# A four-layer kernel whose third layer brings shifted half-rows by DMA in place of a TensorE matmul

## The chip, the core and the metric

The kernel runs on one core of a Trainium2 chip. TensorE (PE in the rows; its weight loads are PEld), VectorE (DVE), ScalarE (ACT) and GpSimd (POOL) each work through a list of instructions of their own, strictly in order. They wait for one another on semaphores. SyncE (SP) issues DMA transfers in the same way. The metric is the time of one execution on the device, in microseconds. The kernel before takes 2806.49 us (median of three runs, 2805.9 to 2806.66).

## The reference, cut to what matters

Four layers follow one another on 16 sequences of 256 tokens of width 128. Each normalises its input, runs an attention and a feed-forward part on it and adds both. The feed-forward part of the third layer is itself a transformer with two sublayers (`DEPTH = 2`), and each sublayer shifts half of the features by one token, twice:

```python
def shift_token(t):
    t1, t2 = jnp.split(t, 2, axis=-1)
    t2 = jnp.pad(t2, ((0, 0), (1, 0), (0, 0)))[:, :-1]
    return jnp.concatenate([t1, t2], axis=-1)

def _layer(x, wqkv, qs, ksc, wo, lg, lb, w1, b1, w2, b2):
    h = shift_token(x)
    q, k, v = jnp.split(h @ wqkv, 3, axis=-1)
    ...                                   # l2norm, rotary, local attention in windows of 64
    x = x + o @ wo
    h = shift_token(x)
    mu = h.mean(-1, keepdims=True)
    var = h.var(-1, keepdims=True)
    h = (h - mu) / jnp.sqrt(var + 1e-05) * lg + lb
    a, g = jnp.split(h @ w1 + b1, 2, axis=-1)
    return x + (a * jax.nn.gelu(g, approximate=False)) @ w2 + b2
```

The change concerns the second shift and the layer norm behind it. A token is a partition, so the shift moves data by one partition: token p of a chunk of 128 needs features 64 to 127 of token p-1, and token 0 of the second chunk needs those of token 127 of the first.

## The kernel before, in words

One sequence at a time is a *batch*: two chunks (`NC = 2`) of 128 tokens on the partitions. The third layer (`layer2` in the code) is pipelined over batches. A *round* has 24 *steps*. In each step PE, ACT and DVE do one piece of attention (the "wide" attention of the layer, or a pair of heads of the local attention of a sublayer), and beside it the *items* that the table `BESIDE` names for that step. `rounds` writes the program of each engine out as 19 pieces: one ahead, rounds 0 to 15 for the sixteen batches, and two more ("last" and "after") in which only late items are left. In a full round four batches are in work: statistics of the next, sublayer 0's attention and wide attention of one, sublayer 0's feed-forward and sublayer 1's attention of the one before, and sublayer 1's feed-forward of the one before that. Sublayer 0's feed-forward stands in rounds 1 to 16 and that of sublayer 1 in rounds 2 to 17. Rounds 1 to 15 hold wide attention beside them.

The order of everything is thus fixed by the table and by the order of the helpers in a step: `scores`, `maxima`, `weighted`, `turned`, then the items on PE; `maxima` (L276, L277), `queries_less_maxima` (L2222), `normalised`, then the items on DVE.

What the items around the change do, with their lines:

- `out l`: PE multiplies the attention of sublayer `l` by its output weights (L1962), DVE adds it to the running value `xl` (L2316). `out 0` stands in step 23, `out 1` in step 3.
- `shift l`: PE multiplies the upper half of the features by a constant matrix `shift2` that moves each row by one partition, in three matmuls (L1970 to L1972). DVE copies the lower half from `xl` (L2320) and the upper half from PE's bank (L2321) into `hs` (named `w_rot` in the rows), and computes mean and variance: two `bn_stats` (L144), a small memset, two `bn_aggr` (L147), one addition (L149). POOL raises the variance to the power -1/2 (L154).
- `apply l`: DVE subtracts the mean and multiplies, one instruction for each chunk (L159).
- `normed l`: PE transposes (L1758), DVE scales (L2331).
- `qk l i`: PE projects queries or keys (L1939), ACT squares them (L2107, tile `l_sq`), DVE rotates them in five instructions (L2304 to L2311) and one small one (L2312); POOL finishes them.
- `up`, `down`: the feed-forward.

Results of PE's items pass through a ring `G` of two PSUM banks in the order of the table; PE fills a bank only when its reader has taken the item two places earlier. The scores of a step use ring `A`, which DVE gives back in `maxima` of the step before. So PE can run ahead of DVE by less than a step.

SP, in this layer, issues two transfers for each sublayer and batch (L1739, L1740, tile `l_v_half`): they move value rows by 64 partitions.

```python
    0: [('wide_o', 1), ('shift', 0)],
    1: [('apply', 0), ('o', 1, 0), ('wide_o', 0)],
    2: [('normed', 0), ('qk', 0, 0), ('o', 1, 1)],
    3: [('qk', 0, 1), ('out', 1)],
    4: [('qk', 0, 2), ('wide_out',)],
    5: [('shift', 1), ('qk_t', 0, 0)],
```

Of the kernel before, what the change touches and what calls it, by code (L numbers as in the profile page):

```python
# [16 lines left out]
P = 128  # L17
# [1012 lines left out]
def layer1(nc, g, B, experts, xbuf, ybuf):  # L1030
# [462 lines left out]
GATHER_AT = (("xnT", ), ("wide_q", ))  # L1493
NO_BANK = ("stats", "norm", "apply", "hand")

# [112 lines left out]
def layer2(nc, g, B, ybuf):  # L1608
# [3 lines left out]
    with ExitStack() as ctx:  # L1612
        def sb(name, shape, dt=FP32):
            return ctx.enter_context(nc.sbuf_tensor("l2_" + name, shape, dt))
# [41 lines left out]
        st2 = Names()  # L1656
        st2.stats, st2.mv, st2.pad = sb("stats2", [P, NC, 6]), sb("mean_var2", [P, NC, 2]), sb("norm_pad2", [1, 1])
        st2.var, st2.rstd = sb("var2", [P, NC]), sb("rstd2", [P, NC])
# [70 lines left out]
        @block.sync  # L1729
        def _(sp):  # L1730
            g.issue_last_loads(sp)

            def one(rd):
                for t in range(STEPS):
                    for x in beside(rd, t):
                        if x[0] == "v" and x[2] == NC - 1:
                            l = x[1]
                            G.wait_taken(sp, rd, x)
                            sp.dma_start(v2_half[l][LD:P, :, :, :], v2[l][0:LD, :, :, :]).then_inc(half_ready[l], 16)  # L1739
                            sp.dma_start(v2_half[l][0:LD, 1, :, :], v2[l][LD:P, 0, :, :]).then_inc(half_ready[l], 16)  # L1740

            rounds(sp, one)
            for l in range(DEPTH):
                sp.wait_ge(half_ready[l], 32 * B)

        @block.tensor
        def _(pe):
# [6 lines left out]
            def one(rd):  # L1754
# [124 lines left out]
                def do(item):  # L1879
# [78 lines left out]
                    elif name == "out":  # L1958
# [185 lines left out]
        def _(dve):  # L2144
            g.wait_consts(dve)
            g.wait_layer(dve, 2)
            for l in range(DEPTH):
                dve.tensor_tensor(tables[:, l, :, :].rearrange("p i (c d) -> p i c d", c=NC),
                                  w["rot2"][:, :, :].rearrange("p i (c d) -> p i c d", c=NC),
                                  w["scale_rows2"][:, l, :, :].unsqueeze(2).to_broadcast([P, 4, NC, LD]), ALU.mult)  # L2150
                dve.memset(hT[l][:, 0:1], 0.0)
            dve.memset(vs[:, :, :, DH:SLOT], 0.0)
            dve.memset(tops[:, :, :, :, :], 0.0)
# [10 lines left out]
            def one(rd):  # L2164
# [6 lines left out]
                for l, of in ((0, "front"), (1, "tail")):  # L2171
                    if of in KINDS[rd[0]]:
                        chain["ln", l] = Chain(dve, ln_chain[l], batch(rd, of), NORM_STEPS(NC))

# [69 lines left out]
                def do(item):  # L2244
# [72 lines left out]
                    elif name == "shift":  # L2317
                        l = of[0]
                        b = G.read(dve, rd, item)
                        dve.tensor_copy(hs[:, :, 0:D // 2], xl[l][:, :, 0:D // 2])  # L2320
                        G.took(dve.tensor_copy(hs[:, :, D // 2:D], chunks(b[:, 0:D])), rd, item)  # L2321
                        G.wait_taken(dve, rd, item)
                        norm_stats(dve, chain["ln", l], hs, st2, NC).then_inc(var2_ready[l], 1)
                    elif name == "apply":
                        l = of[0]
                        dve.wait_ge(rstd2_ready[l], n + 1)
                        norm_apply(dve, hs, hs, st2, NC).then_inc(hn_ready[l], 1)
                    elif name == "normed":
# [473 lines left out]
def load_lists(B):  # L2802
# [161 lines left out]
def shape_constants(tokens):  # L2964
# [134 lines left out]
```

## Time and profile before

| what | value |
|---|---|
| time, median of three runs | 2806.49 us |
| time of the profiled execution | 2805.18 us |
| its span, first to last instruction | 2803.4 us |
| PE busy | 2430.5 us, 87% |
| DVE busy | 2010.8 us, 72% |
| ACT busy | 1678.8 us, 60% |
| POOL busy | 789.9 us, 28% |
| mean granted clock of TensorE | 0.951 |

The third layer fills the stretch from about 667 to 2200 us of the span. Its rounds repeat almost to the hundredth of a microsecond, so one round can stand for the others; the rows below are of a round that begins at 1299.60 us with the scores of step 0. Busy shares over the whole span mix four layers and, within a round, steps with different limits. What a piece of work costs is read at its place: which engine has no gap there, and which one waits for it. In a timeline the bracket behind a row gives the idle time ahead of it and what ended it; a row without a bracket followed the one before at once. A row on a stretch gives its bounds and length, then the busy time and number of instructions of PE, PEld, DVE, ACT and POOL in this order, TensorE's granted clock, the DMA share and GB/s.

### The profile page before, as it was taken

Reading aid. Unit: us, or ns where it says so; the run is one execution under the profiler, and the core shown is the slowest. Engines: PE = TensorE matmul, PEld = TensorE weight load, DVE = VectorE, ACT = ScalarE, POOL = GpSimd, SP = SyncE. Lnnn points to the kernel's source line nnn. Section 1 sums busy time; section 2 is a strip of 40 time slices with the busy share of each in tenths; the row PEclk is TensorE's granted clock in tenths of the full one; section 3 lists DMA queues with packets and bytes.
Section 4 is the critical chain, followed back from the end, with each engine's and each line's share of the span. In section 5 each row is a group of like instructions: output and inputs, shape, how many; then the busy total and the mean of one; then the engine's idle time right before and its main releaser. Section 6 shows DMA issues by size and latency. Waiting matters only on the chain. (4 is left out here: it accounts for less than half of the span.)

```text
span 2803.4 us, 76487 instructions
## 1 busy us (share of the span) xinstructions
PE 2430.5 (87%) x30232; PEld 1818.9 (65%) x30232; DVE 2010.8 (72%) x5914; ACT 1678.8 (60%) x3663; POOL 789.9 (28%) x820
## 2 busy tenths in 40 slices
PE   6858899997889999999999999999997668999964
PEld 6745677774556666566666666666655548999943
DVE  5556544444678777877788777877784599999988
ACT  3334555553465556555555556555653498999997
POOL 3325200002233232313232233322231172111167
PEclk9959999997999999999999999999997688999997
DMA  7101354552000000000000000000000015666511
GB/s 214 39 14 41 107 157 152 152 157 89 11 17 14 5 17 18 16 4 17 17 17 5 15 17 17 15 4 13 14 13 7 1 50 171 204 196 200 186 43 51
DMA packets 104304, 175.16 MB, mean 62 GB/s; under 512 B 16272, under 2 KB 73744, under 8 KB 103824
## 3 DMA queue, kind: packets, MB, share of 16 engines
q1 hardware_dynamic: 94608, 153.20, 18.3%
q0 software_dynamic: 8192, 16.79, 2.1%
q8 instruction: 245, 4.01, 0.6%
q14 instruction: 107, 0.88, 0.1%
q10 hardware_dynamic: 1152, 0.27, 0.0%
HBM read 130.50 MB, written 26.74 MB: 56 GB/s over the span
## 5 line engine op out<-in xcount | busy, mean ns | idle before, releaser
L2015 POOL TENSOR_TENSOR l_rinv<-l_ssm,w_neg_half 128x8 f32<-128x8 f32 x128 | 210.2, 1642 | 563.1 <-DVE l_ssm L2312 563.0
L257 PE MATMUL bank<-l_kT,l_qT 32*128 32x128 f32 (+1 forms) x3072 | 356.4, 351 | 8.4 <-DVE l_qm L1382 6.9
L2046 ACT ACTIVATE l_probsT<-bank 128x768 f32<-128x768 f32 x256 | 208.0, 812 | 248.9 <-PE bank L257 248.7
L257 PE MATMUL bank<-l_qm,l_kT 32*128 32x128 f32 (+1 forms) x3072 | 352.9, 348 | 0.0
L276 DVE TENSOR_REDUCE l_tops<-bank 128x2 f32<-128x256 f32 (+1 forms) x384 | 196.3, 511 | 123.2 <-PE bank L257 120.7
L2724 DVE RECIPROCAL l_rden<-l_den 128x256 f32<-128x256 f32 x128 | 223.9, 1749 | 29.1 <-ACT l_den L2635 28.4
L893 POOL DMA_INDIRECT back<-sorted_y,pos x128 | 125.1, 978 | 381.7 <-DMA sorted_y<-l_y_tile 350.8
L277 DVE TENSOR_REDUCE l_tops<-bank 128x2 f32<-128x512 f32 (+1 forms) x384 | 228.1, 594 | 0.0
L257 PEld LDWEIGHTS bank<-l_kT,l_qT 32*128 32x128 f32 x3072 | 206.8, 191 | 17.0 <-DVE l_qm L1382 8.9
L2181 DVE TENSOR_REDUCE l_negmax<-bank 128x4 f32<-128x512 f32 x128 | 88.4, 691 | 163.6 <-PE bank L1778 163.2
L257 PEld LDWEIGHTS bank<-l_qm,l_kT 32*128 32x128 f32 x3072 | 204.6, 189 | 0.1
L245 PEld LDWEIGHTS bank<-masks 32*128 32x128 bf16 x6144 | 77.1, 93 | 169.5 <-DVE l_tops L277 131.1
L154 POOL TENSOR_TENSOR l_rstd<-l_var,w_neg_half 128x2 f32<-128x2 f32 (+1 forms) x56 | 42.6, 760 | 512.0 <-DVE l_var L149 497.8
L1301 ACT ACTIVATE l_probsT<-bank 128x768 f32<-128x768 f32 x128 | 103.7, 810 | 132.6 <-PE bank L257 132.6
L245 PE MATMUL bank<-masks 32*128 32x64 bf16 x6144 | 128.9, 192 | 56.5 <-DVE l_tops L277 51.6
L268 PE MATMUL bank<-l_probsT,l_vs 128*32 128x256 f32 (+1 forms) x3072 | 165.4, 333 | 0.5 <-ACT l_probsT L1301 0.5
L2070 ACT ACTIVATE l_probs<-bank,l_negmax 128x128 f32<-128x128 f32 x512 | 146.5, 381 | 26.3 <-DVE l_negmax L2181 26.3
L2561 POOL TENSOR_TENSOR l_attnT<-l_q_feat,l_rden 128x256 f32<-128x256 f32 x104 | 77.1, 742 | 300.7 <-DVE l_rden L2724 295.0
L886 POOL DMA_INDIRECT sorted_x<-l_xn,pos x128 | 123.9, 968 | 126.5 <-DVE pos L1023 55.2
L1939 PE MATMUL bank<-w_qkv,l_hT 128*128 128x512 f32 x256 | 141.2, 635 | 2.6 <-DVE l_hidT L2337 1.0
L268 PEld LDWEIGHTS bank<-l_probsT,l_vs 128*32 128x32 f32 x3072 | 80.3, 109 | 92.9 <-issue 59.3
L2053 ACT ACTIVATE l_probs2T<-bank 128x512 f32<-128x512 f32 x128 | 77.3, 604 | 105.6 <-PE bank L1832 105.6
(354 smaller groups left out, 6838.4 us busy)
## 6 DMA issues: line engine op xcount, KB each, us to landing
l_expert<-in_experts SPq DMA_DIRECT2D x72, 768.0 KB, 4.2
l_expert<-in_experts SPq DMA_DIRECT2D x72, 578.0 KB, 3.5
l_x_tile<-sorted_x SPq DMA_DIRECT2D x144, 64.0 KB, 4.1
sorted_y<-l_y_tile SPq DMA_DIRECT2D x144, 64.0 KB, 3.7
l_v_half<-l_v SPq DMA_DIRECT2D x32, 264.0 KB, 3.2
sorted_x<-x_all SPq DMA_DIRECT2D x18, 256.0 KB, 4.0
l_v_half<-l_v SPq DMA_DIRECT2D x32, 132.0 KB, 3.1
l_x<-in_x SPq DMA_DIRECT2D x8, 256.0 KB, 5.0
```

Of the source, the lines that this page charges most:

```text
L245: pe.matmul(diagonal(bank)[:, :, m * SLOT:(m + 1) * SLOT], mask[rows, m, :], g.eyes[rows, :, :], start=(m == 0), stop=False, skip_group_ch ...
L257: lasts.append(pe.matmul(bank[:, at:at + n * P], lhs[:, c * P:(c + 1) * P], rhs[:, x0 * P:(x0 + n) * P], start=False, stop=(i == 1), skip_ ...
L268: last = pe.matmul(bank[SLOT * j:SLOT * (j + 1), x0 * P:(x0 + n) * P], vs[:, c, h, :], pt[:, j, at:at + n * P], start=(i == 1), stop=(i == ...
L276: dve.tensor_reduce(tops[:, 0, :], two[:, :, 0:s], AX.X, ALU.max)
L277: return dve.tensor_reduce(tops[:, 1, :], two[:, :, s:AW], AX.X, ALU.max)
L886: pool.indirect_dma_start(xbuf, bass.IndirectOffsetOnAxis(q.pos[:, k, c:c + 1], 0), q.xn[:, c, :], None).then_inc(sent, 16)
L893: pool.indirect_dma_start(q.back[:, c % GB, k, :], None, ybuf, bass.IndirectOffsetOnAxis(q.pos[:, k, c:c + 1], 0)).then_inc(gathered[c % G ...
L1939: G.filled(pe.matmul(b[:, :], hT[l][:, c * P:(c + 1) * P], w["qkv2"][:, l, (i // 2) * INNER:(i // 2 + 1) * INNER], start=True, stop=True), ...
L2015: pool.tensor_tensor(rinv[:, i, :], ssm[:, i, :], g.neg_half[:, 0:LH], ALU.pow).then_inc(rinv_ready[l], 1)
L2046: Bt.took(act.activation(probsT[:, (j // 2) % 2, 2 * (j % 2):2 * (j % 2) + 2, :], two[:, :, 0:AW], ACT.Exp), rd, use)
L2070: last = act.activation(probs2[:, p % 2, i, c, :], two[:, i, c * P:(c + 1) * P], ACT.Exp, bias=negmax2[:, p % 2, i, c:c + 1])
L2724: dve.reciprocal(rden[:, n % 3, :], den[:, n % 2, :]).then_inc(rden_ready, 1)
```

## The change

Neither PE nor PSUM takes part in the second shift any more. When `out l` has been added, SP issues two transfers from `xl` into a small buffer `hx[l]`: the upper half of rows 0 to 126 goes to partitions 1 to 127, and row 127 of the first chunk to partition 0 of the second. DVE waits for both, takes statistics over the two halves apart (four `bn_stats` of 64 elements), joins them in `bn_aggr`, and `apply` normalises each half of each chunk by its own instruction (four). The three matmuls, the two copies and the matrix `shift2` go. Sublayer 0's `shift`, `apply` and `normed` move from steps 0, 1 and 2 to steps 2, 3 and 4; `shift 1` stays in step 5. Two lines of the table, and the code:

```diff
-    2: [('normed', 0), ('qk', 0, 0), ('o', 1, 1)],
+    2: [('qk', 0, 0), ('o', 1, 1), ('shift', 0)],
...
+                        elif x[0] == "out":
+                            l, half = x[1], D // 2
+                            rows = xl[l]
+                            G.wait_taken(sp, rd, x)
+                            sp.dma_start(hx[l][1:P, :, :], rows[0:P - 1, :, half:D]).then_inc(shift_landed[l], 16)
+                            sp.dma_start(hx[l][0:1, 1, :], rows[P - 1:P, 0, half:D]).then_inc(shift_landed[l], 16)
...
-                        b = G.fill(pe, rd, item, [("out", 1)] if of[0] == 1 else [])
-                        pe.matmul(b[:, 0:D // 2], w["shift2"][:, 0, :], x[:, 0, D // 2:D], start=True, stop=True)
-                        pe.matmul(b[:, D // 2:D], w["shift2"][:, 0, :], x[:, 1, D // 2:D], start=True, stop=False)
-                        G.filled(pe.matmul(b[:, D // 2:D], w["shift2"][:, 1, :], x[:, 0, D // 2:D], start=False, stop=True),
-                                 rd, item)
...
-                        b = G.read(dve, rd, item)
-                        dve.tensor_copy(hs[:, :, 0:D // 2], xl[l][:, :, 0:D // 2])
-                        G.took(dve.tensor_copy(hs[:, :, D // 2:D], chunks(b[:, 0:D])), rd, item)
-                        G.wait_taken(dve, rd, item)
-                        norm_stats(dve, chain["ln", l], hs, st2, NC).then_inc(var2_ready[l], 1)
+                        x, ch, half = xl[l], chain["ln", l], D // 2
+                        dve.wait_ge(shift_landed[l], 32 * (n + 1))
+                        for c in range(NC):
+                            ch.mark(dve.bn_stats(st2.stats[:, c, 0, :], x[:, c, 0:half]))
+                        for c in range(NC):
+                            m = ch.mark(dve.bn_stats(st2.stats[:, c, 1, :], hx[l][:, c, :]))
+                        ch.hold(m, st2.pad[:, :])
+                        for c in range(NC):
+                            m = ch.mark(dve.bn_aggr(st2.mv[:, c, :], st2.stats[:, c, :, :].rearrange("p a b -> p (a b)")))
+                        ch.wait(m)
+                        dve.tensor_scalar(st2.var[:, :], st2.mv[:, :, 1], LN_EPS, None, ALU.add).then_inc(var2_ready[l], 1)
...
-                        norm_apply(dve, hs, hs, st2, NC).then_inc(hn_ready[l], 1)
+                        for c in range(NC):
+                            mean, rstd = st2.mv[:, c, 0:1], st2.rstd[:, c:c + 1]
+                            dve.tensor_scalar(hs[:, c, 0:half], x[:, c, 0:half], mean, rstd, ALU.subtract, ALU.mult)
+                            last = dve.tensor_scalar(hs[:, c, half:D], hx[l][:, c, :], mean, rstd, ALU.subtract, ALU.mult)
+                        last.then_inc(hn_ready[l], 1)
```

On DVE, at the start of a full round of the kernel before, the statistics of sublayer 0 (L2320 to L149) stand between the copy of step 0 (L2275) and the maxima of step 1 (L276, L277):

```order
L2275 COPY w_scale_rows<-bank 128x256
L2320 COPY w_rot<-l_xl 128x2x64
L2321 COPY w_rot<-bank 128x2x64
L144 BN_STATS l_stats<-w_rot 128x6 x2
L59 MEMSET l_norm_pad 1x1
L147 BN_AGGR l_mean_var<-l_stats 128x2 x2
L149 TENSOR_SCALAR l_var<-l_mean_var 128x2
L276 TENSOR_REDUCE l_tops<-bank 128x2
```

On DVE, in step 2 of the same round of the changed kernel, they follow the last instructions of `qk 0 0` and stand ahead of the maxima of step 3:

```order
L2313 TENSOR_TENSOR l_qk_raw<-l_qk_raw,l_rot 128x512
L2314 TENSOR_SCALAR l_ssm<-l_ss 128x8
L2324 BN_STATS l_stats<-l_xl 128x6 x2
L2326 BN_STATS l_stats<-l_hx 128x6 x2
L59 MEMSET l_norm_pad 1x1
L2329 BN_AGGR l_mean_var<-l_stats 128x2 x2
L2331 TENSOR_SCALAR l_var<-l_mean_var 128x2
L276 TENSOR_REDUCE l_tops<-bank 128x2
```

The copies are gone, and six instructions moved behind `qk 0 0`. On DVE, at the end of step 3 of the changed kernel, `apply 0` follows the addition of `out 1` and stands ahead of the maxima of step 4:

```order
L2314 TENSOR_SCALAR l_ssm<-l_ss 128x8
L2318 TENSOR_TENSOR l_xl<-l_xl,bank 128x256
L2338 TENSOR_SCALAR w_rot<-l_xl,l_mean_var,l_rstd 128x64
L2339 TENSOR_SCALAR w_rot<-l_hx,l_mean_var,l_rstd 128x64
L2338 TENSOR_SCALAR w_rot<-l_xl,l_mean_var,l_rstd 128x64
L2339 TENSOR_SCALAR w_rot<-l_hx,l_mean_var,l_rstd 128x64
L276 TENSOR_REDUCE l_tops<-bank 128x2
```

Before, two instructions of 128 elements stood in step 1. On SP, in a full round of the changed kernel, the new transfers follow those of the values (l_v_half); their shape is that of the destination:

```order
L1741 DMA l_v_half<-l_v_0 64x1056
L1742 DMA l_v_half<-l_v_0 64x528
L1741 DMA l_v_half<-l_v_1 64x1056
L1742 DMA l_v_half<-l_v_1 64x528
L1747 DMA l_hx<-l_xl 127x2x64
L1748 DMA l_hx<-l_xl 1x16x4
```

Four transfers of a round became eight (two pairs into `l_hx`), and the transfer of one row stands there as 16 pieces of four elements.

## Rows read from the trace of the kernel before

**Rows 1.** Page, part 1: engine, busy us (share of span) x instructions.
```profile
PE 2430.5 (87%) x30232; PEld 1818.9 (65%) x30232; DVE 2010.8 (72%) x5914; ACT 1678.8 (60%) x3663; POOL 789.9 (28%) x820
```

**Rows 2.** Two stretches: us, busy us (x count) of each engine, clock, DMA.
```profile
1299.60:1307.50 7.90, 7.83 (x105) 5.69 (x104) 7.00 (x26) 1.19 (x2) 0.72 (x1) 1.00 0.00 0
1307.50:1320.30 12.80, 11.16 (x157) 7.59 (x156) 12.49 (x30) 5.30 (x9) 6.56 (x5) 1.00 0.01 3
```

**Rows 3.** Timeline of DVE: start us, us, line, operation, count [idle before <-releaser].
```profile
1302.70 0.23 DVE L2320 COPY w_rot<-l_xl 128x128 f32<-128x128 f32 x1
...
1303.16 0.49 DVE L144 BATCH_NORM_STATS2 l_stats<-w_rot 128x6 f32<-128x128 f32 x2
...
1304.05 0.42 DVE L276 TENSOR_REDUCE l_tops<-bank 128x2 f32<-128x256 f32 x1
...
1305.59 0.59 DVE L159 TENSOR_SCALAR w_rot<-w_rot,l_mean_var,l_rstd 128x128 f32<-128x128 f32 x2
1306.10 0.42 DVE L2275 COPY w_scale_rows<-bank 128x256 f32<-128x256 f32 x1
...
1307.69 0.55 DVE L2331 TENSOR_SCALAR w_rot<-bank,w_ln 128x256 f32<-128x256 f32 x1
1308.44 0.42 DVE L2304 TENSOR_TENSOR l_rot<-bank,l_tables 128x256 f32<-128x256 f32 x1 [0.20 <-ACT l_sq L2107]
...
1314.68 0.41 DVE L2316 TENSOR_TENSOR l_xl<-l_xl,bank 128x256 f32<-128x256 f32 x1
...
1319.26 0.42 DVE L276 TENSOR_REDUCE l_tops<-bank 128x2 f32<-128x256 f32 x1
...
1320.19 0.22 DVE L2320 COPY w_rot<-l_xl 128x128 f32<-128x128 f32 x1
```

**Rows 4.** Timeline of PE, same round and columns.
```profile
1301.89 0.33 PE L1970 MATMUL bank<-l_xl,w_shift 128*128 128x64 f32 x2
...
1302.60 0.29 PE L245 MATMUL bank<-masks 32*128 32x64 bf16 x8
...
1306.35 0.38 PE L1758 MATMUL bank<-w_ident,w_rot 128*128 128x128 f32 x2
1306.58 1.12 PE L1939 MATMUL bank<-w_qkv,l_hT 128*128 128x512 f32 x2
...
1320.34 0.30 PE L245 MATMUL bank<-masks 32*128 32x64 bf16 x16 [0.22 <-DVE l_tops L277]
```

**Rows 5.** Timeline of POOL, same round and columns.
```profile
1312.98 1.04 POOL L2018 TENSOR_TENSOR l_qk_raw<-l_qk_raw,l_rinv 128x512 f32<-128x512 f32 x1
...
1321.96 0.69 POOL L154 TENSOR_TENSOR l_rstd<-l_var,w_neg_half 128x2 f32<-128x2 f32 x1
```

**Rows 6.** DVE groups, 936 to 2000 us: line, shapes, xcount | busy, mean ns | idle.
```profile
L159 DVE TENSOR_SCALAR w_rot<-w_rot,l_mean_var,l_rstd 128x128 f32<-128x128 f32 x48 | 14.3, 341 | 0.0
...
L144 DVE BATCH_NORM_STATS2 l_stats<-w_rot 128x6 f32<-128x128 f32 x48 | 11.7, 285 | 0.8
...
L2320 DVE COPY w_rot<-l_xl 128x128 f32<-128x128 f32 x24 | 5.4, 223 | 0.7
...
L2285 DVE COPY l_xl<-l_xl 128x256 f32<-128x256 f32 x12 | 3.5, 294 | 1.2
```

**Rows 7.** DMA issues of the whole span: KB each, median us to landing.
```profile
w_ones<-in_ones SPq DMA_DIRECT2D x1, 64.0 KB, 2.1
```

**Rows 8.** All transfers into `l_v_half`.
```profile
DMA to landing us min/median/max: 2.9/3.2/4.7
```

**Rows 9.** DMA queues, 1.5 to 2.9 us: packets, MB, share of 16 engines.
```profile
q10 hardware_dynamic: 161, 0.03, 11.2%
```

**Rows 10.** DMA queues, 2801.9 to 2803.3 us, same columns.
```profile
q1 hardware_dynamic: 272, 0.13, 32.0%
```

**Rows 11.** Timeline of DVE at the third layer's end.
```profile
2185.38 0.42 DVE L2316 TENSOR_TENSOR l_xl<-l_xl,bank 128x256 f32<-128x256 f32 x1 [3.49 <-PE bank L1962]
...
2187.23 0.49 DVE L144 BATCH_NORM_STATS2 l_stats<-w_rot 128x6 f32<-128x128 f32 x2
```

More of the change, by code:

```diff
@@ L1464 @@
 BESIDE = {
-    0: [('wide_o', 1), ('shift', 0)],
-    1: [('apply', 0), ('o', 1, 0), ('wide_o', 0)],
-    2: [('normed', 0), ('qk', 0, 0), ('o', 1, 1)],
-    3: [('qk', 0, 1), ('out', 1)],
-    4: [('qk', 0, 2), ('wide_out',)],
-    5: [('shift', 1), ('qk_t', 0, 0)],
+    0: [('wide_o', 1)],
+    1: [('o', 1, 0), ('wide_o', 0)],
+    2: [('qk', 0, 0), ('o', 1, 1), ('shift', 0)],
+    3: [('qk', 0, 1), ('out', 1), ('apply', 0)],
+    4: [('qk', 0, 2), ('wide_out',), ('normed', 0)],
+    5: [('qk_t', 0, 0), ('shift', 1)],
     6: [('qk_t', 0, 1), ('qk_t', 0, 2), ('apply', 1)],
@@ L1493 @@
 GATHER_AT = (("xnT", ), ("wide_q", ))
-NO_BANK = ("stats", "norm", "apply", "hand")
+NO_BANK = ("stats", "norm", "apply", "hand", "shift")
 def stream(item):
@@ L1656, in layer2 @@
         st2 = Names()
-        st2.stats, st2.mv, st2.pad = sb("stats2", [P, NC, 6]), sb("mean_var2", [P, NC, 2]), sb("norm_pad2", [1, 1])
+        st2.stats, st2.mv, st2.pad = sb("stats2", [P, NC, 2, 6]), sb("mean_var2", [P, NC, 2]), sb("norm_pad2", [1, 1])
         st2.var, st2.rstd = sb("var2", [P, NC]), sb("rstd2", [P, NC])
@@ L1685, in layer2 @@
         half_ready = [sem(f"half_ready{l}") for l in range(DEPTH)]
+        shift_landed = [sem(f"shift_landed{l}") for l in range(DEPTH)]
+        hx = [sb(f"hx{l}", [P, NC, D // 2]) for l in range(DEPTH)]
         hand_ready = sem("hand_ready")
@@ L1744, in _ @@
                 sp.wait_ge(half_ready[l], 32 * B)
+                sp.wait_ge(shift_landed[l], 32 * B)
         @block.tensor
@@ L2151, in _ @@
                 dve.memset(hT[l][:, 0:1], 0.0)
+                dve.memset(hx[l][0:1, 0, :], 0.0)
             dve.memset(vs[:, :, :, DH:SLOT], 0.0)
@@ L2172, in one @@
                     if of in KINDS[rd[0]]:
-                        chain["ln", l] = Chain(dve, ln_chain[l], batch(rd, of), NORM_STEPS(NC))
+                        chain["ln", l] = Chain(dve, ln_chain[l], batch(rd, of), 3 * NC)
                 def maxima(t):
@@ L2318, in do @@
                         l = of[0]
-                        b = G.read(dve, rd, item)
-                        dve.tensor_copy(hs[:, :, 0:D // 2], xl[l][:, :, 0:D // 2])
-                        G.took(dve.tensor_copy(hs[:, :, D // 2:D], chunks(b[:, 0:D])), rd, item)
-                        G.wait_taken(dve, rd, item)
-                        norm_stats(dve, chain["ln", l], hs, st2, NC).then_inc(var2_ready[l], 1)
+                        x, ch, half = xl[l], chain["ln", l], D // 2
[9 more added lines that the diff above has]
+                        dve.tensor_scalar(st2.var[:, :], st2.mv[:, :, 1], LN_EPS, None, ALU.add).then_inc(var2_ready[l], 1)
                     elif name == "apply":
                         l = of[0]
+                        x, half = xl[l], D // 2
                         dve.wait_ge(rstd2_ready[l], n + 1)
-                        norm_apply(dve, hs, hs, st2, NC).then_inc(hn_ready[l], 1)
+                        for c in range(NC):
[3 more added lines that the diff above has]
+                        last.then_inc(hn_ready[l], 1)
                     elif name == "normed":
@@ L2818, in load_lists @@
         "q2": (2, [P, NT * P]), "k2": (2, [P, NT * P]), "v2w": (2, [P, D]), "f2": (2, [P, NH]), "bf2": (2, [P, NH]),
-        "out2": (2, [P, WAYS, D]), "shift2": (2, [P, 2, P]),
+        "out2": (2, [P, WAYS, D]),
         "tri2": (2, [P, P]), "tri_back2": (2, [P, P]), "ones2": (2, [P, P]),
```

6 lines of the change are left out of this document (1 added, 5 removed).

## The prediction

> **What bounds the kernel now.** I read the page's busy shares first: PE 87%, DVE 72% [rows 1]. By these alone PE is the bound, and three matmuls less would be a gain. They are averages over four layers, so the second view was busy time in two stretches of one round [rows 2]. In the 7.90 us from the start of step 0, PE is busy 7.83 us and DVE 7.00 us: PE sets the pace. In the next 12.80 us, up to the maxima of step 5, PE is busy 11.16 us and DVE 12.49 us: DVE sets it. The two timelines say it instruction by instruction. On DVE the only gap between 1302.70 and 1320.19 is the 0.20 us that it waits for ACT's squares ahead of `qk 0 0` at 1308.44 [rows 3]. At 1320.34 PE starts the scores of step 6 after having waited for DVE's maxima (0.22 us) [rows 4]. So the round's path runs over PE up to the projection of `qk 0 0` at 1306.58, from there by way of ACT's squares to DVE at 1308.44, over DVE to the maxima of step 5 (1319.26), and back to PE at 1320.34.
>
> The change moves DVE work from the first stretch, where DVE has slack, into the second, where it has none. That is the argument; the rest is its price.
>
> **The change, part by part: one full round.** I follow the path just named, from the start of step 0 to the end of the maxima of step 5.
>
> *PE's part gets shorter.* The three shift matmuls take PE from 1301.89 to 1302.60, 0.71 us; `normed 0`, now in step 4, no longer stands ahead of `qk 0 0`, from 1306.35 to 1306.58, 0.23 us [rows 4]. The projection comes 0.94 us sooner, and with it DVE's work on it: 1308.44 becomes 1307.50. DVE has less to do before that point, so it waits there for the squares instead of working: what it sheds in steps 0 and 1 (the copies 0.46 us, 1302.70 to 1303.16; the statistics; `apply 0`) buys nothing beyond the 0.94.
>
> *DVE's part gets longer by three things.*
> - The statistics of sublayer 0 now stand behind `qk 0 0`. Without the copies they ran from 1303.16 to 1304.05, 0.89 us [rows 3]. Two `bn_stats` of 128 elements become four of 64. One takes 285 ns and the second follows about 0.20 us after the first (0.49 less 0.285) [rows 3, 6]; if a half takes half of that nothing is added, if it takes as long 0.41 us is. I take the middle, 0.20: 1.09 us, bounds 0.89 and 1.30.
> - `apply 0` now stands in step 3. Its two instructions held DVE from 1305.59 to 1306.10, 0.51 us, 0.255 each [rows 3]. Four of half the width cost between 0.51 and 1.02. The nearest slope is that of a copy from SBUF to SBUF: 223 ns at 128 elements, 294 ns at 256, so 64 elements are worth about 0.035 us [rows 6]. That gives 4 x 0.22 = 0.88 us.
> - `normed 0` on DVE moves from step 2 to step 4: 0.55 us, of which some 0.08 overlaps with its neighbour, as the two L159 rows do (1305.59 + 0.59 against 1306.10) [rows 3]. I take 0.47, bounds 0.47 and 0.55.
>
> Sum: -0.94 + 1.09 + 0.88 + 0.47 = **+1.50 us** for a round; bounds +0.93 and +1.93. After this point both kernels have the same work in the same order, except that `shift 1` loses its copies and gains two `bn_stats`, and `apply 1` gains two instructions (0.46 less against 0.20 + 0.37 more, bounds 0 and 0.41 + 0.51); there PE's own list from 1320.34 on is as long as DVE's, so I count it at nothing. The next PE wait hides too: `normed 0` will stand on PE behind `wide_out` and find its bank only when DVE has read `qk 0 2`. It then has to transpose and do the scores of step 5 while DVE finishes that item, adds `wide_out` and scales; I expect no gap on DVE from it.
>
> On POOL the power -1/2 of sublayer 0 now stands behind its two instructions for `qk 0 0`, of which the second ended at 1314.02, 0.94 sooner in the new order; with 0.69 for the power it is done at 1313.8 [rows 5], and `apply 0` wants it at 1315.2: hidden.
>
> Sublayer 0's feed-forward stands beside wide attention in rounds 1 to 15: 15 x 1.50 = 22.5 us. The shift matmuls of sublayer 1 (step 5, the same three, another 0.71 us on PE) lie where PE waits for DVE 2 us later; their removal is worth nothing.
>
> *The transfers.* DVE waits for both transfers ahead of `shift`, and behind it in its list stand the maxima for which PE waits. On SP nothing else is due between these transfers and those of the values, half a round later. When do they land? SP gets going when `out l` has been added (I take 0.1 us for that, an estimate). The trace has no transfer of this shape. From below, the shortest of the transfers into `l_v_half` landed after 2.9 us, the median after 3.2 [rows 8]. [...] If one of the 16 DMA engines carries all 254 packets of 256 B, each has its price: 161 packets of 186 B on average took 11.2% of 16 x 1.4 us, 15.6 ns each [rows 9]; 272 packets of 478 B took 32.0%, 26.4 ns each [rows 10]; in between, 256 B is 18 ns. 254 x 18 ns is 4.6 us (4.0 to 6.7). A 64 KB transfer over all engines landed after 2.1 us [rows 7], of which its own 8 packets per engine are 0.2. So 1.9 + 4.6 = 6.5 us, at most 8.6. [...]
>
> [...]
>
> For sublayer 0 the transfer starts at the end of a round and is wanted 10 us later: hidden at either price. For sublayer 1, `out 1` is added at 1314.68, in the new order 0.15 later (-0.94 + 1.09), until 1315.24; the data land at 1315.34 + 6.5 = 1321.84. DVE arrives at `shift 1` at 1320.19 + 1.50 = 1321.69. The wait is 0.15 us: 14 rounds, 2.1 us. The bounds are none, and 1324.1 against 1322.1, 2.0 us or 28 us in all.
>
> *The end of the layer.* In the last round nothing stands beside the chain. `out 1` is added until 2185.80, statistics began at 2187.23 [rows 11]; now they begin at 2185.90 + 6.5 = 2192.4: 5.2 later, and 0.57 for the divided instructions, 5.8 us (1.6 at a landing of 2.9). The round before it has the same exposure partly covered: between nothing and 5.8, I take 3.
>
> Sum: 22.5 + 2.1 + 5.8 + 3 = 33.4 us. The profiled execution took 2805.18 us, so 2838.6; the median of the runs shown lies 1.3 us above it: **2840 us**. Adding up the lower bounds gives 15 x 0.93 + 1.6 = 15.6 us, 2822; the upper ones 29 + 28 + 16 = 73 us, 2880.
>
> **The rivals.**
>
> *All sixteen engines carry the transfer.* Then it lands in about 3 us, nothing waits in the full rounds, and the end costs 1.6 + 0.57 + some 0.5: 22.5 + 2.7 = 25 us, **2831 us**. For it: this layer's transfers in the trace land after 2.9 to 4.7 us [rows 8]. [...]
>
> *PE is the bound throughout.* Then each removed matmul counts where it stood: 0.71 us in 15 rounds and 0.71 in 14, 20.6 us, less some 5 us at the end: **2791 us**, faster. For it: PE is busy 87% to DVE's 72%. It decides from the point at which DVE's added 2.44 us (1.09 + 0.88 + 0.47) fit into gaps of DVE between 1307.5 and 1320.3; there are 0.31 us of them [rows 2].
>
> *The loss is made good later in the round.* DVE has real gaps only after 1326, waiting for ACT and PE; if work held up there is caught up, only the end remains: **2810 us**, no change that can be told (within 0.2%, 5.6 us). Against it: PE's list restarts from DVE's maxima at 1320.34, and all that follows hangs on it.
>
> **How the numbers follow.** The forecast has 0.58, sixteen engines 0.19, PE as the bound 0.14, a loss made good 0.09. Measurement can tell about 0.2% from no change. Slower is 0.58 + 0.19 = 0.77, same 0.09, faster 0.14. The range, 2808 to 2876, takes in the first rival, most of the third and nearly the upper bound; left out are PE as the bound and the last few microseconds of the packets' price. The likeliest case alone spans 2822 to 2880.
>
> **What would show it.** DVE's gap ahead of `qk 0 0` (0.20 now) grows to some 0.7 us, and new gaps appear ahead of the maxima of steps 1 and 2. PE's transposes of `normed 0` wait about 2 us for DVE's `l_qk_raw`. Transfers into `l_hx` land after 6 to 7 us, and DVE waits a little ahead of the `bn_stats` of sublayer 1. DVE has no gap from `qk 0 0` to the maxima of step 5, and a round takes 1.5 us more. The forecast is wrong if DVE shows gaps between those two, or if the half-width instructions cost half; and it is too low if DVE waits microseconds for `l_hx`.

## The result: 1.6% slower

The changed kernel takes 2850.64 us (median of 8 runs, 2844.75 to 2852.4), the kernel before, on the same chip, 2805.75 us (8 runs). The ratio is 1.0158, with a 95% interval of 1.0147 to 1.0169: 45 us lost, where 33.4 were forecast. The profiled execution took 2851.96 us.

The page of the changed kernel, part 1, answers to [rows 1]:

```profile
PE 2416.8 (85%) x30040; PEld 1801.6 (63%) x30040; DVE 2014.5 (71%) x5980; ACT 1681.2 (59%) x3663; POOL 791.4 (28%) x820
```

PE has 192 matmuls and 13.7 us less to do, DVE 66 instructions and 3.7 us more. No engine's sum explains 45 us, so the time must lie in waits.

**One round, step by step.** The timeline of DVE in a round of the changed kernel, with the columns of [rows 3]. The round begins with the addition of `out 0`. In the round of [rows 3] the same addition is

```profile
1299.70 0.42 DVE L2316 TENSOR_TENSOR l_xl<-l_xl,bank 128x256 f32<-128x256 f32 x1 [1.70 <-PE bank L1962]
```

and in the changed kernel:

```profile
943.55 0.42 DVE L2318 TENSOR_TENSOR l_xl<-l_xl,bank 128x256 f32<-128x256 f32 x1 [1.71 <-PE bank L1972]
...
946.91 0.43 DVE L276 TENSOR_REDUCE l_tops<-bank 128x2 f32<-128x256 f32 x1 [0.42 <-PE bank L257]
...
949.29 0.43 DVE L276 TENSOR_REDUCE l_tops<-bank 128x2 f32<-128x256 f32 x1 [0.41 <-PE bank L257]
...
951.21 0.42 DVE L2306 TENSOR_TENSOR l_rot<-bank,l_tables 128x256 f32<-128x256 f32 x1 [0.56 <-ACT l_sq L2108]
...
953.86 0.34 DVE L2324 BATCH_NORM_STATS2 l_stats<-l_xl 128x6 f32<-128x64 f32 x2
...
954.89 0.42 DVE L276 TENSOR_REDUCE l_tops<-bank 128x2 f32<-128x256 f32 x1
...
958.80 0.31 DVE L2338 TENSOR_SCALAR w_rot<-l_xl,l_mean_var,l_rstd 128x64 f32<-128x64 f32 x1
...
959.69 0.42 DVE L276 TENSOR_REDUCE l_tops<-bank 128x2 f32<-128x256 f32 x1
...
963.93 0.54 DVE L2344 TENSOR_SCALAR w_rot<-bank,w_ln 128x256 f32<-128x256 f32 x1
964.39 0.42 DVE L276 TENSOR_REDUCE l_tops<-bank 128x2 f32<-128x256 f32 x1
...
965.32 0.35 DVE L2324 BATCH_NORM_STATS2 l_stats<-l_xl 128x6 f32<-128x64 f32 x2
```

The gaps are where they were forecast: 0.42 and 0.41 us ahead of the maxima of steps 1 and 2, 0.56 ahead of `qk 0 0` (some 0.7 was forecast), and none from there to the maxima of step 5. `qk 0 0` comes 7.66 us after the addition, where [rows 3] has 8.74: 1.08 sooner. Statistics take 1.03 (953.86 to 954.89), `apply 0` 0.89, `normed 0` 0.46. The maxima of step 5 stand 20.84 us after the addition, before 19.56: **+1.28 us**. DVE does not wait for the transfer: the last row, of sublayer 1's statistics, has no bracket.

This round takes 92.41 us from one addition of `out 0` to the next, before it was 90.92: +1.48 or 1.49. The 0.20 between 1.28 and 1.48 come in step 8. PE waits there three times for a bank, 1.12, 0.38 and 0.39 us, where the kernel before waited 1.02, 0.29 and 0.29. The two kernels' first rows of that step:

```profile
1329.71 0.70 PE L1980 MATMUL bank<-w_rot,w_up 128*128 128x256 f32 x2 [1.02 <-DVE l_hidT L2337]
```
```profile
974.94 0.67 PE L1981 MATMUL bank<-w_rot,w_up 128*128 128x256 f32 x2 [1.12 <-DVE l_hidT L2350]
```

**Rounds of other lengths.** Only five of the 13 rounds that are alike (849.94 to 2062.07 us) take 92.4; one takes 93.05, six take 93.60 to 93.88, one 94.99. The timeline of PE in that longest one, around `normed 0`, with the columns of [rows 4]:

```profile
1238.00 1.16 PE L1939 MATMUL bank<-w_out,w_scale_rows 128*128 128x128 f32 x8 [0.59 <-DVE l_xl L2318]
1241.51 0.66 PE L1768 MATMUL bank<-w_ident,w_rot 128*128 128x128 f32 x2 [2.35 <-DVE l_qk_raw L2308]
...
1242.88 0.64 PE L257 MATMUL bank<-l_kT,l_qT 32*128 32x256 f32 x2
```

and in the round shown above, where the wait is the same and the matmuls are not:

```profile
962.45 0.41 PE L1768 MATMUL bank<-w_ident,w_rot 128*128 128x128 f32 x2 [2.35 <-DVE l_qk_raw L2308]
...
963.22 0.38 PE L257 MATMUL bank<-l_kT,l_qT 32*128 32x256 f32 x2
```

The stretches of these two rounds behind the wait, with the columns of [rows 2]:

```profile
961.50:968.00 6.50, 5.29 (x114) 3.72 (x118) 6.39 (x21) 2.99 (x5) 3.38 (x3) 1.00 0.05 11
...
1241.50:1248.20 6.70, 6.69 (x87) 3.97 (x88) 4.01 (x16) 1.79 (x3) 3.38 (x3) 0.52 0.03 7
```

In the second the granted clock is 0.52, and the same matmuls take 0.64 us in place of 0.38. PE is then busy for the whole stretch while DVE, which had no gap in the other round, works 4.01 of 6.70 us. In this round DVE's maxima once wait 2.1 us for PE. In the kernel before the clock in the stretches of [rows 2] is 1.00, and PE's longest wait from step 0 to step 6 is 0.68 us.

**The end of the layer** answers to [rows 11]:

```profile
2223.26 0.42 DVE L2318 TENSOR_TENSOR l_xl<-l_xl,bank 128x256 f32<-128x256 f32 x1 [3.49 <-PE bank L1972]
2229.36 0.35 DVE L2324 BATCH_NORM_STATS2 l_stats<-l_xl 128x6 f32<-128x64 f32 x2 [5.69 <-DMA l_hx<-l_xl]
```

The data land 5.7 us after the addition. In the whole run DVE waits for `l_hx` three times, 11.3 us in all: this one, 2.26 and 3.33 us in the last rounds.

**Where 46.8 us of the two profiled executions lie** (spans 2850.15 and 2803.38): 1.6 ahead of the first addition of `out 0`; 35.4 in the fifteen rounds behind it; 5.5 from the last addition of `out 0` to the last addition of the layer (`down 1`); 4.2 behind that, in the fourth layer. The last additions of the layer, before and after:

```profile
2198.79 0.42 DVE L2344 TENSOR_TENSOR l_xl<-l_xl,bank 128x256 f32<-128x256 f32 x1 [1.70 <-PE bank L1988]
```
```profile
2241.34 0.42 DVE L2357 TENSOR_TENSOR l_xl<-l_xl,bank 128x256 f32<-128x256 f32 x1 [1.70 <-PE bank L1989]
```

The first and the last of the four parts are not shown to be effects of the change: in the eleven traces of this case the first addition of `out 0` stands between 754.6 and 761.1 us, and the part behind the layer takes 604.6 to 608.8 us, though the code there is the same in all. Of the 35.4, 15 x 1.48 = 22.2 are the price of fifteen rounds that keep the clock (22.5 was forecast). The seven long ones of the 13 like rounds together hold some 10.1 us beyond that. The round ahead of these is 3.55 longer; its clock was at 0.50 to 0.83 in several stretches, where before it fell in one. The round behind them is 2.45 longer, also with a fall.

### The profile page after: what moved, and what is told of

It is laid out like the page before. It is cut to its first block and busy times, and to the rows that moved or that the text cites. A ratio compares the mean times of both kernels' runs of the same rounds, so it can differ in the third digit from the quotient of the medians.

```text
span 2850.2 us, 76245 instructions
## 1 busy us (share of the span) xinstructions
PE 2416.8 (85%) x30040; PEld 1801.6 (63%) x30040; DVE 2014.5 (71%) x5980; ACT 1681.2 (59%) x3663; POOL 791.4 (28%) x820
## 5 line engine op out<-in xcount | busy, mean ns | idle before, releaser
L276 DVE TENSOR_REDUCE l_tops<-bank 128x2 f32<-128x256 f32 (+1 forms) x384 | 196.8, 512 | 147.6 <-PE bank L257 145.2
L277 DVE TENSOR_REDUCE l_tops<-bank 128x2 f32<-128x512 f32 (+1 forms) x384 | 228.2, 594 | 0.0
L1949 PE MATMUL bank<-w_qkv,l_hT 128*128 128x512 f32 x256 | 141.3, 636 | 13.7 <-DVE l_qk_raw L2308 11.7
L2108 ACT ACTIVATE l_sq<-bank 128x512 f32<-128x512 f32 x128 | 76.3, 596 | 109.6 <-PE bank L1949 109.6
L2019 POOL TENSOR_TENSOR l_qk_raw<-l_qk_raw,l_rinv 128x512 f32<-128x512 f32 x128 | 137.1, 1071 | 10.0
```

What stands on the lines that cost most here:

```text
L276: dve.tensor_reduce(tops[:, 0, :], two[:, :, 0:s], AX.X, ALU.max)
L277: return dve.tensor_reduce(tops[:, 1, :], two[:, :, s:AW], AX.X, ALU.max)
L1949: G.filled(pe.matmul(b[:, :], hT[l][:, c * P:(c + 1) * P], w["qkv2"][:, l, (i // 2) * INNER:(i // 2 + 1) * INNER], start=True, stop=True), ...
L2019: pool.tensor_tensor(heads, heads, rinv[:, i, :].unsqueeze(2).to_broadcast([P, LH, LD]), ALU.mult).then_inc(qkn_ready[l], 1)
```

## The experiments

The theory after the result: (1) the work moved behind `qk 0 0` costs some 1.5 us a round; (2) PE's wait ahead of `normed 0` lets the granted clock fall, which costs 1.2 us in each round in which it does; (3) the slow transfer costs at the end only. Rivals: the transfers themselves make the long rounds; the half-width instructions, not their place, are what costs; the long rounds have nothing to do with PE's idleness.

All kernels in one table. "Round" is the shortest of the 13 like rounds, "long" counts those more than 0.7 us above it, "wait" is PE's longest from step 0 to step 6 of a round, with the least and the most where rounds differ. The last three columns are each from one profiled execution.

| kernel | ratio to before (95%) | round, us | long | wait, us |
|---|---|---|---|---|
| before | 1 | 90.92 | 0 | 0.68 |
| after | 1.0158 (1.0147 to 1.0169) | 92.41 | 7 | 2.35 |
| steps only | 1.0166 (1.0149 to 1.0183) | 93.12 | 11 | 1.80 to 1.91 |
| faster transfers | 1.0132 (1.0115 to 1.0148) | 92.37 | 11 | 2.35 |
| faster transfers, old steps | 1.0136 (1.0119 to 1.0153) | 92.36 | 8 | 1.60 to 2.13 |
| wait filled | 1.0107 (1.0090 to 1.0124) | 92.35 | 0 | 0.74 |
| wait half filled | 1.0103 (1.0085 to 1.0121) | 92.37 | 0 | 1.46 |
| `normed 0` in step 5 | 1.0084 (1.0065 to 1.0103) | 92.13 | 0 | 0.76 |
| before, `normed 0` in step 5 | 1.0046 (1.0030 to 1.0061) | 91.35 | 6 | 0.89 to 1.09 |
| whole rows | 0.9982 (0.9971 to 0.9993) | 90.38 | 0 | 0.77 |
| whole rows, `normed 0` in step 4 | 1.0062 (1.0044 to 1.0080) | 90.62 | 11 | 1.97 |

### PE's wait filled with work

```diff
-                        for c in range(NC):
+                        for c in [c for again in range(3) for c in range(NC)]:
                             for y in range(WAYS):
                                 last = pe.matmul(b[:, c * P:(c + 1) * P], oT[:, y, c * P:(c + 1) * P], w["out2"][:, y, :],
```

> The changed kernel with the four matmuls of wide_out done three times over (the same result), so that PE works for 2.3 us of the 2.35 us that it waited ahead of normed 0. Theory (that wait is what lets the granted clock fall): no fall behind normed 0, all rounds 92.4 us, 12 us less than the changed kernel: about 2839. Rival (the fall comes from something else, or the long rounds have another cause): as the changed kernel, 2851, or longer by the added matmuls where they do not fit, 2 to 10 us more.

Measured: 2834.68 us, 14 us less than the changed kernel by the ratios (1.0158 less 1.0107); in the two traces the fifteen rounds are 11.7 us shorter. PE's timeline, and the stretch behind the wait:

```profile
1231.12 2.94 PE L1939 MATMUL bank<-w_out,w_scale_rows 128*128 128x128 f32 x24 [0.60 <-DVE l_xl L2318]
1234.62 0.41 PE L1768 MATMUL bank<-w_ident,w_rot 128*128 128x128 f32 x2 [0.56 <-DVE l_qk_raw L2308]
...
1234.60:1241.30 6.70, 6.41 (x138) 4.41 (x142) 6.55 (x25) 3.73 (x7) 3.37 (x3) 1.00 0.03 7
```

Sixteen more matmuls in the rows, a wait of 0.56 us instead of 2.35, a clock of 1.00, and no long round among the 13. Work that nobody uses makes the kernel faster, so the wait's harm is not the time PE stands idle but the clock behind it. The shortest round is unchanged (92.35): in these rounds the added matmuls remove the falls and nothing else.

### Half of it

As above with `range(2)`.

> The changed kernel with the matmuls of wide_out done twice in place of three times: PE's wait ahead of normed 0 is 1.2 to 1.5 us, between the 2.35 of the changed kernel (8 of 14 rounds with a fall) and the 0.56 of the run with the wait filled (none). Theory (the longer the wait, the likelier the fall): fewer falls than in the changed kernel, 2835 to 2845. Rival (any wait behind this item does it, or the added matmuls themselves took the falls away by another way): as many falls as in the changed kernel, about 2850.

Measured: 2835.18 us, no long round:

```profile
1238.79 0.41 PE L1768 MATMUL bank<-w_ident,w_rot 128*128 128x128 f32 x2 [1.46 <-DVE l_qk_raw L2308]
```

The number I gave was met, at its lower end, and fewer falls too, though none at all was more than I expected.

### The steps without the transfers

The kernel before, whose table gets the six lines of the changed kernel:

```diff
-    0: [('wide_o', 1), ('shift', 0)],
-    1: [('apply', 0), ('o', 1, 0), ('wide_o', 0)],
-    2: [('normed', 0), ('qk', 0, 0), ('o', 1, 1)],
...
+    2: [('qk', 0, 0), ('o', 1, 1), ('shift', 0)],
+    3: [('qk', 0, 1), ('out', 1), ('apply', 0)],
+    4: [('qk', 0, 2), ('wide_out',), ('normed', 0)],
```

> The matmul shift of before, with nothing changed but the steps: shift 0, apply 0 and normed 0 stand in steps 2, 3 and 4. Theory (moved work costs, on a stretch where DVE has no gaps): PE reaches qk 0 0 0.94 us sooner, but copies and statistics (0.46 + 0.89), apply 0 (0.51) and normed 0 (0.47) now stand behind it: +1.39 us a round, 15 rounds +21 us, and no loss at the end of the layer: 2827 us. PE's wait ahead of normed 0 is some 0.7 us shorter than in the changed kernel, as the shift matmuls lie in it; if the granted clock falls behind it all the same in some rounds, up to 13 us more: 2840. Rival (the transfers cost the time, not the steps): within 5 us of before.

Measured: 2850.05 us, as slow as the changed kernel without a single new transfer. The rival is out. That the two times agree is chance, though: by the traces the fifteen rounds are 50.5 us longer than before (35.4 in the changed kernel), and the end of the layer, without transfers, is 4.2 shorter (5.5 longer in the changed kernel). My own number missed by 10 us or more: the shortest round is 2.2 us longer than before, not 1.39, and eleven of 13 are long. PE now waits twice:

```profile
1232.27 0.41 PE L1970 MATMUL bank<-l_xl,w_shift 128*128 128x64 f32 x2 [1.80 <-DVE l_qk_raw L2306]
...
1242.13 0.41 PE L1758 MATMUL bank<-w_ident,w_rot 128*128 128x128 f32 x2 [1.90 <-DVE l_qk_raw L2306]
```

and DVE waits 0.45 us for the shift matmuls of sublayer 1, which the kernel before had ready (`shift 1` now stands behind `qk_t 0 0` in step 5). That leaves some 0.4 us of the 0.8 that I have not traced. The clock falls behind the first of PE's two waits, ahead of `shift 0`, in eight of the 13 rounds, and behind the second in four.

### Faster transfers

The changed kernel; the 127 rows go as 112 and 15, and `hx` is twice as wide so that row 127 can go as one piece of 127 elements (the semaphore updates at the ends of the lines are left out):

```diff
-  sp.dma_start(hx[l][1:P, :, :], rows[0:P - 1, :, half:D])
-  sp.dma_start(hx[l][0:1, 1, :], rows[P - 1:P, 0, half:D])
+  sp.dma_start(hx[l][1:113, :, half:D], rows[0:112, :, half:D])
+  sp.dma_start(hx[l][113:P, :, half:D], rows[112:P - 1, :, half:D])
+  sp.dma_start(hx[l][0:1, 1, 1:D], rows[P - 1:P, 0, 1:D])
```

> [...] Theory: the data land about 3.5 us after the addition instead of 5.6; no full round waited for them, so the rounds keep their three lengths and only the end of the layer gains 3 to 6 us: 2844 to 2848. Rival (the landing sets the long rounds): they go back to 92.4 us or less and the time falls by 13 us or more, below 2838.

Measured: 2842.62 us. The transfers of SP in the changed kernel and here (start, us on SP), and DVE's wait at the end:

```profile
1318.05 0.73 SPq L1747 DMA_DIRECT2D l_hx<-l_xl  x1
1318.83 2.79 SPq L1748 DMA_DIRECT2D l_hx<-l_xl  x1
```
```profile
2224.02 0.65 SPq L1747 DMA_DIRECT2D l_hx<-l_xl  x1
2224.71 0.96 SPq L1748 DMA_DIRECT2D l_hx<-l_xl  x1
2225.71 0.67 SPq L1749 DMA_DIRECT2D l_hx<-l_xl  x1
...
2227.42 0.35 DVE L2325 BATCH_NORM_STATS2 l_stats<-l_xl 128x6 f32<-128x64 f32 x2 [3.43 <-DMA l_hx<-l_xl]
```

The landing falls from 5.7 to 3.4 us, and the end of the layer from 5.5 to 1.4 us above that of before. The rounds keep their lengths, the long ones included (eleven of 13). So the transfers cost at the end, some 4 us, and not in the rounds. The time came out 1.4 us below my range.

Two things were changed at once. The packets in the trace of the changed kernel tell them apart in part. The 254 packets of 256 B of the 127 rows start one behind the other from 2225.12 to 2228.84. Of the sixteen pieces of row 127, fifteen move at 2227.92 to 2228.06, and the last at 2228.86, behind the last packet of the 127 rows. So the 127 rows, one behind another, hold the landing back by some 0.8 us beyond the fifteen pieces. With faster transfers the 254 packets start from 2225.32 to 2226.45, and row 127 goes last, at 2227.04. The rest of the 2.3 us, some 1.5, would then belong to the issue of the one row, 2.79 us on SP. That is an estimate: no run changed one of the two alone.

### Faster transfers in the old steps

The same, with the table of before.

> The same faster transfers with the steps of before: shift 0, apply 0 and normed 0 in steps 0, 1 and 2. Theory: steps 0 and 1 are PE's; without three matmuls PE reaches qk 0 0 0.71 us sooner, and DVE's work stays where DVE has slack, if the data land within 3.5 us of the addition of out 0: -0.7 us a round, 15 rounds -10.6 us, end of the layer +2 to +4: 2797 to 2800, faster than both kernels. Rival (the half-width instructions, not the steps, cost the time): 2815 or more. If the data come later, DVE waits in step 0 for each microsecond beyond 3 and the gain goes.

Measured: 2843.55 us; I had expected 2797 to 2800. What DVE, PE and the clock did:

```profile
1221.91 0.35 DVE L2325 BATCH_NORM_STATS2 l_stats<-l_xl 128x6 f32<-128x64 f32 x2 [0.88 <-DMA l_hx<-l_xl]
...
1224.02 0.29 PE L245 MATMUL bank<-masks 32*128 32x64 bf16 x8 [1.20 <-DVE l_tops L277]
...
1226.10:1229.10 3.00, 2.74 (x26) 1.20 (x29) 2.37 (x7) 0.92 (x2) 0.00 (x0) 0.55 0.02 5
```

The landing of 3.4 us is 0.88 too late for step 0. With 1.03 of statistics behind it DVE gives the scores' bank back late, PE waits 1.20 us, and the clock falls to 0.55. Even a round without a fall is 1.4 us longer than before. My expectation had the right condition in its last sentence and the wrong number: it allowed a landing of 3 to 3.5 us, and DVE's gaps in steps 0 and 1 where this work does not stand in them, 0.42 and 0.41 us in the changed kernel, cannot take 1.03 of statistics and 0.89 of `apply`. By its number the rival (2815 or more) came true, but the wait for the landing is in that number, so this run does not show what the half width costs.

The clock falls in eight of the 13 rounds, each time behind this wait in step 1 (1.2 to 2.1 us). PE also waits ahead of the scores of step 6, in every round and for 1.60 or 1.61 us, which in most of the 13 is longer than in step 1, and the clock falls behind that wait in none:

```profile
1240.33 0.29 PE L245 MATMUL bank<-masks 32*128 32x64 bf16 x16 [1.60 <-DVE l_tops L277]
```

### `normed 0` in step 5

```diff
-    4: [('qk', 0, 2), ('wide_out',), ('normed', 0)],
-    5: [('qk_t', 0, 0), ('shift', 1)],
+    4: [('qk', 0, 2), ('wide_out',)],
+    5: [('qk_t', 0, 0), ('normed', 0), ('shift', 1)],
```

> The changed kernel with normed 0 in step 5, behind the transposes of qk_t 0 0, in place of step 4: PE's wait of 2.35 us is broken up by the scores of step 5, and DVE's scaling (0.46 us) leaves the stretch that sets the pace. Theory (long waits of PE let the clock fall; DVE's work up to the maxima of step 5 sets the round): no fall behind normed 0, a round about 0.5 to 0.7 us below 92.4, with the end of the layer as in the changed kernel: 2824 to 2831. Rival (moving it changes nothing, PE waits as long in all and the clock falls as often): 2845 or more.

Measured: 2831.08 us, no long round. PE's wait is cut in pieces:

```profile
1232.52 0.29 PE L245 MATMUL bank<-masks 32*128 32x64 bf16 x16 [0.67 <-DVE l_tops L277]
1235.91 0.41 PE L1768 MATMUL bank<-w_ident,w_rot 128*128 128x128 f32 x2 [0.76 <-DVE x_all L2281]
1236.76 0.29 PE L245 MATMUL bank<-masks 32*128 32x64 bf16 x16 [0.44 <-DVE l_tops L277]
```

The falls went as said; of the 0.5 to 0.7 us that a round was to get shorter only 0.28 came, and the time lies at the upper end of my range. Step 6 does begin 0.45 us sooner after the addition (21.46 for 21.91), yet step 8 only 0.08 sooner: DVE's scaling was moved into a stretch that DVE sets as well. The 0.28 is about what the three waits of step 8 give back, which are 1.02, 0.29 and 0.29 again.

### Whole rows: 0.2% faster than before

The changed kernel with four transfers (112, 15 and 128 rows and, for row 127, 67 elements), which bring the lower halves too. Statistics and `apply` are those of before, without copies, on two full-width chunks. `low` is the buffer seen as two chunks, `flat` the rows with both chunks in one line; the semaphore updates are left out again:

```diff
+  sp.dma_start(low[1:113, :, half:D], rows[0:112, :, half:D])
+  sp.dma_start(low[113:P, :, half:D], rows[112:P - 1, :, half:D])
+  sp.dma_start(low[:, :, 0:half], rows[:, :, 0:half])
+  sp.dma_start(hx[l][0:1, D + half:2 * D + 3], flat[P - 1:P, half:D + 3])
...
+    1: [('o', 1, 0), ('wide_o', 0), ('shift', 0)],
+    3: [('qk', 0, 1), ('out', 1), ('apply', 0)],
+    5: [('qk_t', 0, 0), ('normed', 0), ('shift', 1)],
```

> Transfers bring whole shifted rows: upper halves in 112 and 15 rows, lower halves of 128 rows, and 67 elements for row 127, so that statistics and apply work on full width as before, without copies and without matmuls; shift 0 in step 1, apply 0 in step 3, normed 0 in step 5. Theory: DVE reaches qk 0 0 1.08 us sooner than before, gets 0.51 more work behind it, and has no copies: -0.57 us a round where DVE sets the pace, no long wait of PE, 15 rounds -8 us, end of the layer +3 to +5: 2800 to 2803, a little faster than before. Rival (behind the maxima of step 5 PE is the bound again, or the clock falls at another wait): 2808 to 2820.

Measured: 2801.5 us (10 runs), within my range, against 2806.56, ratio 0.9982 (0.9971 to 0.9993). It is a small gain, but the interval lies below 1. DVE in one round, from the addition at 1207.78:

```profile
1213.01 0.48 DVE L144 BATCH_NORM_STATS2 l_stats<-l_hx 128x6 f32<-128x128 f32 x2
...
1215.42 0.42 DVE L2310 TENSOR_TENSOR l_rot<-bank,l_tables 128x256 f32<-128x256 f32 x1 [0.20 <-ACT l_sq L2112]
...
1222.01 0.60 DVE L159 TENSOR_SCALAR w_rot<-l_hx,l_mean_var,l_rstd 128x128 f32<-128x128 f32 x2
...
1226.77 0.42 DVE L276 TENSOR_REDUCE l_tops<-bank 128x2 f32<-128x256 f32 x1
```

The statistics lie in the gap ahead of `qk 0 0`, which still comes 7.64 us after the addition. The maxima of step 5 stand at 18.99, 0.57 less than before, and the round is 0.54 shorter. The fifteen rounds are 7.3 us shorter together, and the end of the layer is 1.1 longer, where 3 to 5 were expected.

### Two controls for it

`normed 0` put back into step 4, all else as in the kernel with whole rows:

> The kernel with whole rows, with normed 0 alone put back into step 4, where the changed kernel has it. Theory (the place of normed 0 makes the long wait of PE, and the long wait the falls of the clock): PE waits some 2 us ahead of normed 0 again (2.35 less the 0.38 by which apply is shorter), 0.46 us a round come back, and the clock falls in some rounds at 1.2 us each: 2809 to 2822. Rival (whole rows, or the place of shift 0, are what keeps the clock up): no fall, 2808 or less.

Measured: 2822.77 us, and eleven of 13 rounds are long. PE's row, and the stretch behind it:

```profile
1231.61 0.41 PE L1772 MATMUL bank<-w_ident,w_rot 128*128 128x128 f32 x2 [1.97 <-DVE l_qk_raw L2312]
...
1231.60:1235.00 3.40, 3.39 (x52) 1.75 (x53) 3.32 (x10) 0.96 (x2) 1.99 (x2) 0.63 0.06 15
```

One item in another step costs 22 us by the ratios, a little more than expected, and a round without a fall is only 0.24 longer (3.6 us in fifteen). Most of it is the clock: the eleven long rounds hold 14.0 us.

The kernel before with `normed 0` alone moved to step 5 (`5: [('normed', 0), ('shift', 1), ('qk_t', 0, 0)]`):

> The kernel before (matmul shift) with normed 0 alone moved from step 2 to step 5, ahead of shift 1. It tells how much of a gain of the run with whole rows is due to that move alone. Theory: PE reaches qk 0 0 0.23 us sooner and DVE loses 0.46 us from the stretch ahead of the maxima of step 5, of which 0.2 to 0.4 us count; -0.2 to -0.4 us a round: 2799 to 2802. Rival (PE, with two more waits, lets the clock fall): 2810 or more.

Measured: 2821.5 us. The rival holds, and my number misses by 20 us. The move, which helps where the shift is a transfer, hurts where it is a matmul. PE waits for DVE ahead of `shift 1` and again ahead of `qk_t 0 0`, for the bank of `normed 0`, and the clock falls to 0.72 over the next 6 us:

```profile
1321.81 0.43 PE L1970 MATMUL bank<-l_xl,w_shift 128*128 128x64 f32 x2 [0.89 <-DVE x_all L2279]
1323.29 0.97 PE L1758 MATMUL bank<-w_ident,l_qk_raw 128*128 128x128 f32 x4 [0.59 <-DVE w_rot L2331]
...
1323.20:1329.20 6.00, 5.91 (x88) 4.34 (x92) 4.00 (x18) 2.73 (x5) 1.74 (x2) 0.72 0.00 0
```

Both waits are there in all 13 rounds and the clock falls in six; that they are its cause is argued, not tested. Even the shortest round is 0.43 longer than before, where 0.2 to 0.4 less were expected. So the gain of whole rows is not one of moving `normed 0` alone.

## Why the prediction was right in its direction and some 12 us short

By the medians 45 us were lost where 33.4 were forecast. By the two traces it is 46.8: the rounds took 10.8 more than forecast, the end of the layer 3.3 less, and 5.8 lie where the code is the same.

- *PE sets steps 0 and 1, DVE the rest up to step 5.* Right: no DVE gap from `qk 0 0` to the maxima of step 5, and PE as the bound throughout (2791) is out.
- *The round's sum.* Taken: -0.94 + 1.09 + 0.88 + 0.47 = 1.50. Measured up to the same maxima: -1.08 + 1.03 + 0.89 + 0.46 = 1.30, and 1.28 by the timeline. Half-width instructions are far from half price: `bn_stats` takes 216 and 212 ns where [rows 6] has 285 at full width, `apply` 309 and 311 where [rows 6] has 341. By the timelines halving costs 0.14 us for the statistics and 0.38 for `apply`; the rest of the 1.28 comes of the place. The whole round's +1.48 agrees with 1.50 partly by chance: 0.20 of it comes in step 8, which the prediction had at nothing.
- *"The next PE wait hides too".* This is the step that failed. The wait was foreseen at about 2 us and measured at 2.35; it is hidden in the rounds that keep the clock. Its cost was put at nothing because PE has time to spare there. The clock fell behind it in seven of 13 rounds, which cost 10.1 us. All fifteen rounds took 10.8 us more than the 24.6 that were forecast for them. Behind the same wait of 2.35 us for a bank the trace has a clock of 0.52 in one round and 1.00 in another.
- *The landing.* Taken 6.5 us after issue, with a wait of 0.15 us a round (2.1 us in all). Measured 5.7 after the addition, and no wait in any full round. That one of the sixteen DMA engines carries all 254 packets was the author's assumption, and no run shows it: the trace does not say which engine moved a packet. What the trace shows in its place is that the packets start one behind the other, with at most two under way at a time and a mean share of 0.08 of the sixteen engines (one is 0.0625) over 3.6 us. So the 127 rows do hold the landing back, at 18 ns a packet as taken; but a packet starts every 14.7 ns, before the one ahead of it has ended, so that the 254 take 3.7 us in place of 4.6. The 1.9 us beside the packets was worked out from a transfer of another shape, with eight packets to an engine as the author's estimate; by 5.7 less 3.7 it was 2.0. The first rival's landing after about 3 us is out. In the run with faster transfers the 224 packets of the 112 rows all start within 0.48 us, at a mean share of 0.55. That the sixteen pieces hold SP for 2.79 us was not foreseen. With both changed the data land after 3.4.
- *The end.* Taken 5.8 + 3 = 8.8; measured 5.5 up to the last addition of the layer, so this term was 3.3 too large and made up for part of what the clock cost.
- *A loss made good later* (2810) is out, by the round of 92.41.

What stays open is which rounds the clock falls in. It does so in seven of 13 behind 2.35 us in the changed kernel, in eleven behind the same 2.35 with faster transfers and behind 1.97 with whole rows, in none behind 1.46 alone, and in none behind 1.60 ahead of step 6, but in eight behind 1.2 to 2.1 in step 1 and in six behind 0.89 and 0.59 that follow each other closely. The length of the longest wait does not order these. Each count is of one execution, and the four with faster transfers lie 9 us apart, so seven and eleven need not be a difference between the kernels. Nor was the longer wait for a bank in step 8 tried by itself: it is there in each of the kernels in which `up 0 0` stands an odd number of places of ring `G` behind `normed 0`, and in none in which the number is even. That fits a second bank to wait for, and is argued only.

## What to carry to other kernels

A wait of PE that lies off the path can cost time by the clock behind it (here 2.35 us, with a clock of 0.52 behind it in the longest round): before moving an item so that PE waits ahead of it, look at the granted clock behind like waits, and try spreading the wait over several steps or putting spare matmuls into it. Here the length of a wait did not tell which ones cost, so measure each. When work is moved from a stretch that one engine sets into one that another sets, count it there at full price, and the halves of a divided instruction at what a half of that kind takes (`apply` 0.89 us for 0.51, the statistics 1.03 for 0.89). Look at how a transfer is cut: 112 and 15 rows and one whole piece landed 2.3 us sooner than 127 rows and sixteen pieces.

## What the runs showed of the hardware

- Work whose result nobody needs, 1.8 us of matmuls a round (2.94 less 1.16) put into a wait of PE, made a kernel 14 us faster: none of the 13 like rounds was long, where seven had been, and the clock behind the wait was 1.00 in the round shown, where it had been 0.52 in the longest of the seven.
- The 254 packets of a transfer of 127 rows took 18 ns each and went one behind the other for 3.7 us; as 112 and 15 rows they went in 1.1 us.
- A transfer of 64 elements of one row, cut into sixteen pieces of four, held SP for 2.6 to 2.8 us; 127 or 67 elements in one piece 0.67 us, 127 rows 0.73, 15 rows 0.96.
- `bn_stats` of 64 elements took 0.75 of the time of 128, `apply` of 64 elements 0.91.
